# Bias rows and a mask moved within TensorE's queue, another order in the causal attention, and a regrouped quantised feed-forward

**Profile.** One profiled execution on the slowest core, in us unless ns is written; L12 is line 12 of the kernel. 1 busy time (PEld: TensorE's weight loads), 2 busy tenths in 40 slices (PEclk: granted clock), 3 DMA queues, 4 the chain that ended last, 5 costly groups with the idle time before them and its releaser, 6 DMA issues. The chain is left out here.

```text
span 1133.8 us, 16720 instructions; the slowest of 8 cores (1125.1 to 1133.8 us)
## 1 busy us (share of the span) xinstructions
PE 1000.0 (88%) x5297; PEld 556.0 (49%) x5297; DVE 668.5 (59%) x1686; ACT 599.9 (53%) x1372; POOL 408.0 (36%) x623
## 2 busy tenths in 40 slices
PE   7997889999999778899699999988989998898765
PEld 3564443455555555467344444465434444556434
DVE  4674566999999839312475442672844444743645
ACT  3662247999999814342128775043087771341231
POOL 5001005777777526100174342530643343511101
PEclk9998999999999998799899999899999998998886
DMA  2403704000000016000100000020300000011000
GB/s 76 131 1 57 203 1 149 2 1 2 1 1 1 1 22 220 1 1 1 55 1 1 1 1 1 0 75 1 130 1 1 1 1 1 0 72 78 0 1 2
DMA packets 8297, 36.80 MB, mean 32 GB/s; under 512 B 913, under 2 KB 1425, under 8 KB 6930
## 3 DMA queue, kind: packets, MB, share of 16 engines
q1 hardware_dynamic: 8210, 35.73, 10.0%
HBM read 35.66 MB, written 0.07 MB: 32 GB/s over the span
## 5 line engine op out<-in xcount | busy, mean ns | idle before, releaser
L1030 DVE MAX8 sel_best<-bank 128x8 f32<-128x512 f32 x256 | 166.3, 686 | 13.3 <-PE bank L887 7.8
L1481 DVE CUSTOM_DVE_ANT_0 w_e<-bank,key_add 128x512 f32<-128x512 f32 x128 | 87.5, 686 | 115.1 <-PE bank L1423 99.8
L200 POOL TENSOR_TENSOR rstd<-spread,minus_half 128x4 f32<-128x4 f32 (+1 forms) x19 | 18.5, 973 | 374.3 <-DVE spread L169 280.7
L124 PE MATMUL bank<-const_sb 128*128 128x512 f32 (+1 forms) x226 | 120.5, 671 | 26.4 <-DMA const_sb<-in_constants 7.0
L1099 ACT ACTIVATE sel_side<-bank,sel_best 128x512 bf16<-128x512 f32 x192 | 137.1, 732 | 9.0 <-DVE sel_best L1030 9.0
L978 POOL TENSOR_SCALAR sel_bars<-sel_side 128x512 bf16<-128x512 bf16 x192 | 118.5, 617 | 48.7 <-ACT sel_side L1099 39.3
L1471 POOL TENSOR_SCALAR w_e<-w_e,xn 128x512 f32<-128x512 f32 x128 | 88.0, 692 | 130.9 <-DVE xn L1489 130.9
L1525 ACT ACTIVATE w_et<-bank 128x512 f32<-128x512 f32 x128 | 76.1, 597 | 46.8 <-PE bank L1423 46.0
L1515 ACT ACTIVATE w_e<-w_e,xn 128x512 f32<-128x512 f32 x128 | 91.8, 717 | 1.2 <-DVE xn L1481 1.2
L1423 PEld LDWEIGHTS bank<-const_sb,w_e 128*128 128x128 f32 x512 | 54.4, 141 | 71.0 <-issue 38.9
L124 PEld LDWEIGHTS bank<-const_sb 128*128 128x128 f32 x226 | 47.0, 220 | 73.3 <-issue 72.3
(11 more groups left out here) (388 smaller groups left out, 1961.1 us busy)
## 6 DMA issues: line engine op xcount, KB each, us to landing
arena<-in_ffn SPq DMA_DIRECT2D x8, 1024.0 KB, 10.8
arena<-in_relative SPq DMA_DIRECT2D x16, 448.0 KB, 15.3
arena<-in_cross SPq DMA_DIRECT2D x8, 896.0 KB, 11.7
arena<-in_self SPq DMA_DIRECT2D x8, 512.0 KB, 7.3
small_sb<-in_early SPq DMA_DIRECT2D x1, 1945.5 KB, 14.2
arena<-in_ffn SPq DMA_DIRECT2D x4, 409.0 KB, 6.5
small_sb<-in_late SPq DMA_DIRECT2D x1, 1504.5 KB, 6.4
arena<-in_rope SPq DMA_DIRECT2D x4, 256.0 KB, 6.5
```

The source lines that it names most:

```text
L124: core.nc.tensor.matmul(core.bank[bank][:, :cols], core.ident, core.warm[:, :cols], start=True, stop=True)
L1030: nc.vector.max(best[:, u % RING, r, :], scored(u)).then_inc(found[r].sem, found[r].step())
L1481: nc.vector.tensor_tensor_reduce(out=e_sb[:, u % NE, :], in0=s_bank[u % NS][:], in1=key_add, scale=-scale, scalar=3.0e38, op0=ALU.add, op1 ...
```

**Starting point.**

- time before, two runs: 1134.2 and 1220.65 us, median 1177.43
- the profiled execution's own time: 1135.6 us
- its span on the slowest core (1125.1 to 1133.8 over the eight): 1133.8 us
- TensorE matmul, weight load: 1000.0 us (88%), 556.0 us (49%)
- VectorE, ScalarE, GpSimd: 668.5 (59%), 599.9 (53%), 408.0 us (36%)
- mean granted TensorE clock, eight cores: 0.950 to 0.960 of full speed
- stretch from 26 to 92 us, causal attention: TensorE 59.81, VectorE 43.35, ScalarE 42.10 us busy, clock 0.97
- stretch from 412 to 460 us, around the masked attention: TensorE 39.54, VectorE 34.52, GpSimd 25.47 us busy, clock 0.89
- stretch from 1037 to 1083 us, around the quantised feed-forward: TensorE 36.89, VectorE 26.21, ScalarE 11.15 us busy, clock 0.85

**Computes.**

```python
# layer 0 attention: 16 heads of 8 columns
att = jnp.einsum('bhtd,bhsd->bhts', q, k) / math.sqrt(D)
att = jax.nn.softmax(jnp.where(causal, att, -jnp.inf), axis=-1)
y = jnp.einsum('bhts,bhsd->bhtd', att, v)

# layer 1 attention to the context: 16 heads of 8 columns, 77 keys, mask of ones and zeros
scores = jnp.einsum('bhqd,bhkd->bhqk', q, k) / sqrt(8)
scores = jnp.where(mask == 0, jnp.float32(NEG), scores)      # NEG = -1e11
out = softmax(scores) @ v;  return out @ Wo + bo

# layer 2, twice: self-attention, attention to the context (16 heads of 64 columns), feed-forward
x = attention(h, h, Wq, Wk, Wv, Wo, bo, pe_q, pe_q, mask) + x
x = attention(h, ctx, cWq, cWk, cWv, cWo, cbo, pe_q, pe_k, None) + x
x = gelu(h @ ff_w1 + ff_b1) @ ff_w2 + ff_b2 + x

# layer 2, quantised feed-forward, 128 -> 512 -> 128
def act_quant(x):
    scale = 127.0 / jnp.clip(jnp.max(jnp.abs(x), axis=-1, keepdims=True), 1e-05)
    return jnp.clip(jnp.round(x * scale), -128.0, 127.0) / scale
def bitlinear(x, w, b):
    return jnp.einsum('bsd,fd->bsf', act_quant(rmsnorm(x)), weight_quant(w)) + b
h = gelu(bitlinear(x, w1, b1));  return bitlinear(h, w2, b2)
```

**Modification.** Five things are different. In the causal attention TensorE issues the transposes and value products of a step before the next scores, ScalarE copies before it takes exponentials, and the values come four steps behind, not three. In the self-attention, in the attentions to the context and in the feed-forward with a bias row, one product of 512 columns writes the bias to the whole bank before the output products, which then all accumulate. The mask of the masked attention is a bf16 array of 0 and -2^100 that TensorE writes to the score bank by a product with the identity, and the scores accumulate on it; VectorE's and GpSimd's mask operations are gone, and the masked attention has the lags of the unmasked one. The quantised feed-forward is one block: scale products are formed before anything is multiplied by them, the input is quantised by tile in one operation, and the subtraction of 12582912 is the bias of ScalarE's copy after the transpose. The scales of the hidden values are computed for two tiles at a time, and its second bias row is added to the residual in the middle of the stage.

```diff
@@ causal_attention @@
-    TURN_LAG, COPY_LAG, VALUE_LAG = 2, 2, 3
+    TURN_LAG, COPY_LAG, VALUE_LAG = 2, 2, 4
...
             for i in range(STEPS):
-                if i + 1 < PAIRS:
-                    scores(i + 1)
                 if i < TURN_LAG + 1:
                     keep_busy(core, 2, bank=6)
                 if 0 <= i - TURN_LAG < PAIRS:
...
                     turn(2 * (i - TURN_LAG) + 1)
                 if i in value_at:
                     values(value_at[i])
+                if i + 1 < PAIRS:
+                    scores(i + 1)
                 if i in take_at:
                     turn_group(take_at[i])
...
                     take(take_at[i])
+                if 0 <= i - COPY_LAG < PAIRS:
+                    copy(2 * (i - COPY_LAG))
                 if i < PAIRS:
                     exps(2 * i)
                     exps(2 * i + 1)
-                if 0 <= i - COPY_LAG < PAIRS:
-                    copy(2 * (i - COPY_LAG))
...
@@ paired_self_attention @@
-                last = p == PAIRS - 1
                 for qt in range(TB):
-                    y = y_bank[:, qt * C:(qt + 1) * C]
-                    ins = nc.tensor.matmul(y, o_t[:, qt * P:(qt + 1) * P], wo(p), start=True, stop=not last)
-                    if last:
-                        ins = nc.tensor.matmul(y, core.ones_row[0:1, :], bo, start=False, stop=True)
+                    ins = nc.tensor.matmul(y_bank[:, qt * C:(qt + 1) * C], o_t[:, qt * P:(qt + 1) * P], wo(p),
+                                           start=p > 0, stop=True, skip_group_check=True)
                 ins.then_inc(sig["out_done"].sem, sig["out_done"].step())
             for sem, value in loads:
                 pe.wait_ge(sem, value)
+            nc.tensor.matmul(y_bank[:], core.ones_row[0:1, :], wide(bo, TB, 1), start=True, stop=True)
...
@@ paired_context_attention @@
-    LAG, NE = 2 if mask else 3, 4
+    LAG, NE = 3, 4
...
+                if mask is not None:
+                    for j in range(2):
+                        tiles = mask[:, b * TB + 2 * j:b * TB + 2 * j + 2, :]
+                        nc.tensor.matmul(s_bank(u, j)[:, :HALF], core.ident_bf, wide(tiles, 2, 2), start=True,
+                                         stop=True)
                 for qt in range(TB):
                     ins = nc.tensor.matmul(s_bank(u, qt // 2)[:, qt % 2 * 2 * KC:(qt % 2 + 1) * 2 * KC],
-                                           q_of(b, p, qt), k_pair(b, p), start=True, stop=True)
+                                           q_of(b, p, qt), k_pair(b, p), start=mask is None, stop=True,
+                                           skip_group_check=mask is not None)
...
+                slot = g % (H // 2 // per_group)
                 if g >= 1:
                     pe.wait_ge(sig["out_added"].sem, sig["out_added"].at(g))
-                slot = g % (H // 2 // per_group)
+                if slot == 0:
+                    nc.tensor.matmul(y_bank[:], core.ones_row[0:1, :], wide(bo, TB, 1), start=True, stop=True)
+                pe.wait_ge(sig["o_done"].sem, sig["o_done"].at(g + 1))
                 for qt in range(TB):
-                    y = y_bank[:, qt * C:(qt + 1) * C]
-                    ins = nc.tensor.matmul(y, o_t[:, g % 2, qt * P:(qt + 1) * P], wo(slot), start=True, stop=slot > 0)
-                    if slot == 0:
-                        ins = nc.tensor.matmul(y, core.ones_row[0:1, :], bo, start=False, stop=True)
+                    ins = nc.tensor.matmul(y_bank[:, qt * C:(qt + 1) * C], o_t[:, g % 2, qt * P:(qt + 1) * P],
+                                           wo(slot), start=slot > 0, stop=True, skip_group_check=True)
...
-            ahead = 1 if mask is None else 2
-            for i in range(-ahead, U + LAG + 3):
-                if i + ahead < U:
-                    scores(i + ahead)
+            for i in range(-1, U + LAG + 3):
+                if i + 1 < U:
+                    scores(i + 1)
...
+                for bank, g in zip(banks, parts):
+                    ins = nc.vector.tensor_reduce(mx[:, u, g], bank, AXX, ALU.max)
+                found = mark(ins)
+                total = sums(u - 1)
+                then(found)
+                for bank, g in zip(banks, parts):
+                    ins = nc.vector.tensor_tensor(s[:, g, :], bank, wide(mx[:, u, g], KC, 2), ALU.subtract)
                 ins.then_inc(sig["s_taken"].sem, sig["s_taken"].step())
+                factors(u - 1, total)
...
-            def add_mask(u):
-
-                b, p = units[u]
-                s4 = s_sb[:, u % 2].rearrange("p (t h) k -> p t h k", h=2)
-                pool.wait_ge(sig["s_taken"].sem, sig["s_taken"].at(u + 1))
-                nc.gpsimd.tensor_tensor(s4, s4, wide(mask[1][:, b * TB:(b + 1) * TB, :], 2, 2), ALU.add).then_inc(
-                    sig["masked"].sem, sig["masked"].step())
-
             nc.gpsimd.memset(e_t[64:P], 0.0).then_inc(sig["aux_pool"].sem, sig["aux_pool"].step())
             pool.wait_ge(sig["aux_pool"].sem, sig["aux_pool"].at(1))
-            if mask is not None:
-                add_mask(0)
-                add_mask(1)
...
@@ feed_forward, down_part @@
-                hidden_ready(pe, first[r + 1] - 1)
                 if r >= 2:
                     pe.wait_ge(sig["y_added"].sem, sig["y_added"].at(r - 1))
+                if row is not None:
+                    nc.tensor.matmul(core.bank[4 + r % 2][:], core.ones_row[0:1, :], wide(row, TB, 1), start=True,
+                                     stop=True)
+                hidden_ready(pe, first[r + 1] - 1)
                 m = w(0).shape[-1]
                 for t in range(TB):
                     out = core.bank[4 + r % 2][:, t * P:(t + 1) * P]
                     for c in range(nch):
                         ins = nc.tensor.matmul(out, hid[:m, r % 2, c, t * P:(t + 1) * P], down(c),
-                                               start=c == 0, stop=c == nch - 1 and row is None)
-                    if row is not None:
-                        ins = nc.tensor.matmul(out, core.ones_row[0:1, :], row, start=False, stop=True)
+                                               start=c == 0 and row is None, stop=c == nch - 1,
+                                               skip_group_check=row is not None)
...
@@ bit_feed_forward, the lines after the change @@
+    x_bank, row_bank = (core.bank[5], core.bank[3]), core.bank[6]
+    PAIRS = NT // 2
+
+    def out(t):
+
+        return core.bank[(4, 7, 5, 6)[t]][:, 0:C]
     with nc.Block() as block:
         @block.tensor
         def _(pe):
+            def turn_input(t):
+
+                pe.wait_ge(sig["norm_rows"].sem, sig["norm_rows"].at(t + 1))
+                ins = nc.tensor.transpose(x_bank[t // 2][:, t % 2 * P:(t % 2 + 1) * P], core.xn[:, t, :], ident)
+                if t % 2 == 1:
+                    ins.then_inc(sig["norm_turned"].sem, sig["norm_turned"].step())
+
+            def first(t):
+
+                pe.wait_ge(sig["xn_taken"].sem, sig["xn_taken"].at(t // 2 + 1))
+                if t >= 2:
+                    pe.wait_ge(sig["s_taken"].sem, sig["s_taken"].at(t - 1))
+                nc.tensor.matmul(core.bank[t % 2][:], xq_t[:, t, :], w1q[:], start=True, stop=True).then_inc(
+                    sig["mm_done"].sem, sig["mm_done"].step())
+
             def turn(t):
                 pe.wait_ge(sig["prod_done"].sem, sig["prod_done"].at(t + 1))
             def second(t):
                 pe.wait_ge(sig["turn_taken"].sem, sig["turn_taken"].at(t + 1))
                 for c in range(4):
+                    ins = nc.tensor.matmul(out(t), hq_t[:, t, c, :], w2q[:, c * P:(c + 1) * P], start=c == 0,
+                                           stop=c == 3)
+                ins.then_inc(sig["y_done"].sem, sig["y_done"].step())
+
+            nc.tensor.matmul(row_bank[:], core.ones_row[0:1, :], wide(b2_row, NT, 1), start=True, stop=True).then_inc(
+                sig["row_ready"].sem, sig["row_ready"].step())
+            keep_busy(core, 4)
             for t in range(NT):
+                turn_input(t)
+            for t in range(NT):
+                first(t)
+            keep_busy(core, 5, bank=2)
+            for pair in range(PAIRS):
+                if pair:
+                    keep_busy(core, 2, bank=6, cols=256)
+                turn(2 * pair)
+                turn(2 * pair + 1)
+                second(2 * pair)
+                second(2 * pair + 1)
         @block.scalar
         def _(act):
+            act.wait_ge(sig["zeroed"].sem, sig["zeroed"].at(1))
+            for pair in range(PAIRS):
+                act.wait_ge(sig["norm_turned"].sem, sig["norm_turned"].at(pair + 1))
+                nc.scalar.activation(xq_t[:, 2 * pair:2 * pair + 2, :].rearrange("p t c -> p (t c)"),
+                                     x_bank[pair][:, :2 * P], ACT.Identity,
+                                     bias=minus_round[:, 0:1]).then_inc(sig["xn_taken"].sem, sig["xn_taken"].step())
             for t in range(NT):
```

(144 more changed lines are left out.)

135 lines of the change are left out of this document (9 added, 126 removed).

**Effect.** Run time went down by 3.5%.

The changed kernel takes 0.9651 of the time of the kernel before (95% interval 0.963 to 0.9671). The lowest time is 1095.68 us, against 1134.2 us before; the profiled execution took 1094.62 us, against 1135.6 us. The gain is 38 to 41 us; 21 us had been forecast.

The account below looks back on a forecast made before the run. TensorE was busy 88%, but each changed stage was priced by its own limit. Terms of 7.5, 5, 5.5, 2 and 3 us made 23 off 1134.2; slightly discounted, 1113 us, range 1100 to 1127.

Parts of the forecast that it names:

- the ends of self-attention and feed-forward: Ends of self-attention and feed-forward: replacing 16 bias records each, 4.5 and 3.9 us, saves 5.5 us over four calls.
- the attentions to the context: Three context attentions: replacing the bias rows there saves 2 us.
- the rows also space the output products: Bias rows at the ends of self-attention and feed-forward: interleaving also spaces the output matmuls; no separate size.
- discount of 2 us for gaps and a lower clock: Whole kernel: a little taken off the 23 us for gaps that move and a lower clock where TensorE idles.
- the order of work in the causal attention: Causal attention: transposes ahead of the next scores fill part of TensorE's 9.9 us wait for exponentials; 3 us off.
- TensorE is nearly full there: Causal attention: TensorE has little room left, so the new order gains only 3 us.
- The mask: Masked attention, 43.5 us: TensorE adds the mask, VectorE's operations fall from 4.0 to 2.8 us a unit; 5 us off.
- TensorE would be the limit while it makes scores and transposes together: Masked attention: with the mask on TensorE, that engine limits at some 3.5 us a unit.
- the transposes start no earlier, as their lag grows from two units to three: Masked attention: the longer lag keeps the start of the transposes from moving earlier.
- The quantised feed-forward: Quantised feed-forward, 25.9 us: a chain of short dependent steps, shortened by 7.5 us in sum.
- The part ahead of the first dequantisation: Quantised feed-forward: folding scale products and rounding removes two of three passes; first dequantisation about 3 us earlier.
- The strongest way to a slower kernel: Causal order starves VectorE, 32 pairs wait 0.7 us more, mask gains nothing: about 1140 us; slower by over 2% 0.05.

**Why the prediction was wrong.**

The time was forecast at 1113 us, with a range from 1100 to 1127 us. The measured ratio of 0.9651 (0.963 to 0.9671) puts it at 1095 us for the 1134.2 us that the forecast started from. The direction was right, and every stage from which a gain was forecast gave one; two terms of the sum were far too small. The changed stages, with the one behind the quantised feed-forward, lost 43.4 us: about 18.5 us for the bias rows, 10.5 us for the causal order, 7.1 us for the quantised feed-forward, 5.7 us for the mask and 1.6 us behind the quantised feed-forward. About 4 us came back in stages without a change, in part at a lower clock.

**The main cause of the gain, and of the miss, is that the bias rows no longer stand between the output products: 18.5 us, where the forecast had 7.5 us.** For the ends of self-attention and feed-forward it had 5.5 us, for the attentions to the context 2 us. With the rows of the first group put back, the stages took 11.1 us more than in a run without them on the same chip: 2.3 us in the self-attentions, 3.9 us in the feed-forwards, and 4.9 us in the attentions to the context behind the self-attentions, whose code is the same in both. With the rows of the second group put back, the three attentions to the context took 2.0, 2.3 and 3.1 us more. That is 18.5 us, and the stages in which only these rows changed, with 2.0 us of the masked one, also lost 18.5 us from the kernel before to the changed one.

The mis-sized term is the price of the rows, which was that of their length (one wide product of about 1 us in place of four narrow ones). For the first group this was nearly right where the rows stand: 6.2 us for 5.5 us. What it lacked is what comes behind them, 4.9 us, part of it in filler products at the head of the next stage: 4.85 us with the rows on one core, 2.81 us without. While 128-column output products and one-row products alternated, the granted clock fell to the lower of its two levels (1.2 GHz of 2.4): the same output product took 0.49 us at first and 0.80 us near the end, and the scores behind such a run took 2.08 us where they take 1.21 us in the changed kernel. For the second group even the length was too small: an unmasked attention took 1.4 us more on the cores that kept their clock in it (64.0 us for 62.6 us), and 3.1 us more on the others (65.7 us), where the forecast had 0.7 us a call. As the forecast said, the rows also space the output products: these start 0.42 us behind the row before them, where four of them in succession take 1.0 us. The forecast's discount of 2 us for gaps and a lower clock had the wrong sign for the changed stages: in the unmasked attentions the granted clock went up from 0.96 and 0.95 to 1.00. It did have a counterpart in the 4 us that the unchanged stages gave back.

**The second cause is the order of work in the causal attention, priced at 3 us and worth 10.5 us.** The forecast's argument was that TensorE was nearly full there and that its 9.9 us of waits for exponentials could be filled only in part. The stage went from 89.4 to 78.9 us, and with the whole causal order put back it took 89.4 us again. The step that failed was "TensorE is nearly full there". It was busy for 80.0 of 89.4 us; with the new order it is busy for 74.5 of 78.9 us. So 5.0 us of the gain are idle time and 5.5 us busy time, for which the forecast had no term. (About 1 us of the gain is the clock: on the four cores of two runs with the old order that had a clock of 0.99, the stage took 88.4 to 88.5 us. Why the same products keep TensorE busy for a shorter time beyond that stays open.) The waits for exponentials were 9.9 us at its weight loads and 3.9 us more at its products, and fell to 3.1 us at the loads, with none at the products.

The forecast also priced the move on TensorE alone, and it works only with the one on ScalarE. With only ScalarE's order put back the stage took 87.7 us: ScalarE waited 16.8 us for maxima with copies behind them in its queue, and TensorE 7.9 us for the banks that these copies free. With only TensorE's order put back it took 109.2 us, 20 us more than with both old orders, as each engine then stood behind the other. So TensorE's order alone earns 1.7 us, ScalarE's alone costs 20 us, and both together earn 10.5 us. Values four steps behind rather than three earn about 1 us of that (79.5 us for 78.2 us on the same chip).

The Trainium skill, page "Perfetto Trace Analysis", section "Tensor Engine Instruction (MATMUL, LD_WEIGHTS)", says that ScalarE, VectorE and GpSimd take their work strictly in order. The trace agrees: with exponentials first on ScalarE and the new order on TensorE, ScalarE sat idle for 16.8 us in waits for maxima, with the copies of the older unit behind them in its queue, while TensorE waited 7.9 us for such copies.

**The mask was priced at 5 us and is worth 5.5 to 5.7 us, in part by luck.** The masked attention went from 43.5 to 36.0 us, and 2.0 us of that are its bias rows, by the run that put them back; the mask alone was not run, so its share is a difference. That TensorE would be the limit while it makes scores and transposes together was right: a unit takes 3.3 us there (from 425.46 to 428.74 us between two mask products). The step that failed was "the transposes start no earlier, as their lag grows from two units to three". They start 9.4 us after the first product, not 12.4 us, because until then the pace is VectorE's, which without the mask and GpSimd's addition went down to 2.35 us a unit. So 3.0 us of the gain come from a place where the forecast had none, and the pace behind it gave less than the forecast's 5 us.

**The quantised feed-forward came out near its forecast, 7.5 us, with help from the clock.** It lost 7.1 us by the median core (26.1 to 19.0 us). The part ahead of the first dequantisation gave 2.7 us of the forecast 3 us, and the part behind it 4.4 us of 4.5 us, on a core at clock 1.00. On three of the eight cores the stage took 20.7 us at clock 0.93, the clock of before, and gained 5.4 us. There the four filler products at its head took 5.40 us where they take 3.70 us, with the real work behind them. A product and its bias row still alternate for four tiles shortly ahead of this stage in the changed kernel (on core 0 the product goes from 0.49 to 0.80 us within them); that this is where the lower clock comes from was not put to a test. Not forecast: the stretch behind the stage, with no change in it, lost another 1.6 us, with the clock up from 0.90 to 1.00. No run took the parts of this stage apart; that its last row products caused the lower clock behind it is argued from the other stages and not shown.

The strongest way to a slower kernel, that the causal order starves VectorE of scores, did not happen with both orders changed, though VectorE's waits for scores rose from 2.7 to 8.8 us. With only TensorE's order put back the kernel took 1128.08 us, which shows what a mismatch of the two costs.

**What to carry to other kernels.**

Where two engines hand work to each other twice in one step (scores to exponentials, then transposes to copies), write down both queues side by side, and move the older unit's work ahead of the newer one's on both engines. Here the move on ScalarE alone cost 20 us, on TensorE alone it earned 1.7 us, and on both 10.5 us. Before such a change is priced, look at what stands behind each wait in the waiting engine's own queue, not only at how busy the other engine is. Price a run of short products by its length and by the granted clock behind it, into the next stage: a bias written once for the whole bank by one wide product saved 18.5 us here, where the length alone had been priced at 7.5 us. And where filler products stand ahead of real work, price them at the lower clock too: 5.40 us for 3.70 us, and 4.85 us for 2.81 us.

**What the runs showed of the hardware.**

- TensorE's clock fell without a gap in its work. By its records it was busy throughout the alternating output and row products in the second unmasked attention, and the scores behind them took 2.08 us for 1.21 us. It fell in other places too: in the kernel before the scores of the masked attention took 2.42 us for 1.31 us behind a wait of 2.23 us.
- The same code did not meet this spell at the same place on every core. With the rows of the attentions to the context put back, four cores met it in the first unmasked attention (65.7 us, and 14.1 us for the feed-forward behind it) and four in that feed-forward (64.0 us and 15.6 us); the sum was 2.9 to 3.1 us above the changed kernel on all eight.
- A wrong pairing of two queues cost more than both old orders: 109.2 us against 89.4 us, part of it through the clock, which fell to 0.84 in the stage.
